# Gate-and-value layer of a two-branch block: 14 of its 32 weight blocks per half computed with seven block products instead of eight

### What is the reference?

```
xn  = layernorm(x)
out = x + [attention(xn) + xn] + ffn(xn)

attention: layernorm again, q, k, v, alpha = xn2 @ Wq, Wk, Wv, sigmoid(xn2 @ Wa + ba)   (1024 -> 512, 8 heads of 64)
           k = k / |k| per head;  S = a_t * S + k_t v_t^T;  o_t = S q_t;  o @ Wo        (512 -> 1024)
ffn:       u = silu(xn @ W1.T * w1_s) * (xn @ W2.T * w2_s)                              (1024 -> 4096, W1 and W2 ternary)
           h = gelu(u @ H1.T * h1_s);  h = gelu(h @ H2.T * h2_s)                        (4096 -> 4096, ternary)
           h @ W3.T * w3_s                                                              (4096 -> 1024)
```

### What does the change do?

For the weight blocks i = 6 to 19 (slots 12 to 39) of each half, the gate tile and the value tile for both column halves, which are a 2 x 2 block product of [W1; W2] (each cut in two along the contraction) with xn (cut in two along the contraction and along time), are made by seven products of 4 matmuls in place of eight. W1's two parts are a11 and a12, W2's are a21 and a22. VectorE makes four sums of weight blocks for every i and four sums of xn once in each half (slots 4 to 7); ScalarE copies three partial results out of PSUM for every i, and VectorE adds two of them back in. The two silus of a block now stand together in the even slot behind it. The matmul for the sums of squares of k moves from the banks `pG` to `pH`, the scores of q and k go one slot later (`QK_AFTER` 3 to 4), and the pieces of a slot stand in another order on ScalarE and VectorE. In memory, `w1b`/`w2b` sit two ring slots on, with the new sums in the two before; `wv` and `wo` have moved, `wo` is loaded at block 22, and in the second half the loads of blocks 1 and 2 and of `wv` wait for later products. The core of the diff:

```diff
+W_FIRST, W_END = 6, 20
+N_WB = W_END - W_FIRST
+N_S = N_U - 2 * N_WB
+W_ORDER = [(i - (name == "P4"), name) for i in range(W_FIRST, W_END + 1)
+           for name in ("P1", "P5", "P4", "P6", "P3", "P2", "P7")]
+W_ORDER = [(i, name) for i, name in W_ORDER if W_FIRST <= i < W_END]
+W_INDEX = {step: n + 1 for n, step in enumerate(W_ORDER)}
+N_WP = len(W_ORDER)
+def by_blocks(k):
+    return 2 * W_FIRST <= k < 2 * W_END
+def plain(k):
+    return k if k < 2 * W_FIRST else k - 2 * N_WB
...
+TX_AT = (4, 5, 6, 7)
...
-SQ_AFTER, TK_AFTER, QK_AFTER = 3, 8, 3
+SQ_AFTER, TK_AFTER, QD_AFTER, QK_AFTER = 3, 8, 3, 4
...
-    for _p in range(NIC):
-        if _k - K_AT[_p] - SQ_AFTER in (0, 1):
-            G_INDEX["sq", _p, _k - K_AT[_p] - SQ_AFTER] = len(G_INDEX)
...
+        def w_banks(i):
+            return pu[2 * (i % 2)][:, :], pu[3][:, :], pu[1][:, :]
+        def w_blocks(h, i):
+            w1, w2, s = w1b[3 * h + i % 3], w2b[3 * h + i % 3], w_sum[2 * h + i % 2]
+            return (w1[:, 0:512], w1[:, 512:1024], w2[:, 0:512], w2[:, 512:1024],
+                    s[:, 0:512], s[:, 512:1024], s[:, 1024:1536])
+        def x_block(c, ti):
+            return xn[:, :].rearrange("q (c t) -> q c t", t=TH)[:, 4 * c:4 * c + 4, ti * 512:(ti + 1) * 512]
...
             def load_u(h, i):
-                if i >= 3:
-                    gp.wait_ge(pe_u, N_U * h + U_DONE[i - 3])
+                if i - 3 in U_DONE:
+                    gp.wait_ge(pe_u, N_S * h + U_DONE[i - 3])
+                elif i >= 3:
+                    gp.wait_ge(pe_wu, N_WP * h + W_INDEX[i - 3, "P4"])
...
                 (i, ti), K = U_UNIT[k], N_U * h + k
-                if k >= 2:
+                if k == 2 * W_END:
+                    pe.wait_ge(ve_u, K - 2)
+                elif k >= 2:
                     pe.wait_ge(ve_u, K - 1)
                 for wb, ld, bank, done in ((w1b[3 * h + i % 3], u1_ld[i % 3], pu[2 * (k % 2)], pe_gate),
                                            (w2b[3 * h + i % 3], u2_ld[i % 3], pu[2 * (k % 2) + 1], pe_u)):
                     pe.wait_ge(ld, u_loads(h, i))
+                    if done is pe_u and k == 2 * W_END:
+                        block_product(h, i - 1, "P4")
+                        pe.wait_ge(ve_u, K - 1)
                     for ic in range(NDC):
                         op = pe.matmul(bank[:, :], wb[:, ic * 128:(ic + 1) * 128], cols(xn, ic, ti),
                                        start=(ic == 0), stop=(ic == NDC - 1))
                     op.then_inc(done, 1)
...
+            def block_product(h, i, name):
+                X, Y, Z = w_banks(i)
+                a11, a12, a21, a22, s1, s2, s4 = w_blocks(h, i)
+                n = N_WB * h + i - W_FIRST
+                if name == "P1":
+                    pe.wait_ge(ve_u, N_U * h + (2 * i - 1 if i == W_FIRST else 2 * i - 2))
+                    pe.wait_ge(u1_ld[i % 3], u_loads(h, i))
+                    bank, w, x = X, a11, x_block(0, 0)
+                elif name == "P5":
+                    if i > W_FIRST:
+                        pe.wait_ge(ve_c12, n)
+                    pe.wait_ge(ve_us, 4 * n + 1)
+                    pe.wait_ge(ve_tx, 4 * h + 1)
+                    bank, w, x = Z, s1, tx[0][:, :].rearrange("q (c t) -> q c t", t=512)
+                elif name == "P4":
+                    pe.wait_ge(ve_c22, n + 1)
+                    pe.wait_ge(ve_tx, 4 * h + 4)
+                    pe.wait_ge(u2_ld[i % 3], u_loads(h, i))
+                    bank, w, x = X, a22, tx[3][:, :].rearrange("q (c t) -> q c t", t=512)
+                elif name == "P6":
+                    pe.wait_ge(ac_cy, n + 1)
+                    pe.wait_ge(ve_us, 4 * n + 2)
+                    pe.wait_ge(ve_tx, 4 * h + 2)
+                    bank, w, x = X, s2, tx[1][:, :].rearrange("q (c t) -> q c t", t=512)
+                elif name == "P3":
+                    pe.wait_ge(ac_p5, n + 1)
+                    pe.wait_ge(ve_us, 4 * n + 4)
+                    bank, w, x = Z, s4, x_block(1, 1)
+                elif name == "P2":
+                    bank, w, x = Y, a12, x_block(1, 0)
+                else:
+                    pe.wait_ge(ac_cu, n + 1)
+                    pe.wait_ge(ve_us, 4 * n + 3)
+                    pe.wait_ge(ve_tx, 4 * h + 3)
+                    bank, w, x = X, a21, tx[2][:, :].rearrange("q (c t) -> q c t", t=512)
+                for ic in range(4):
+                    op = pe.matmul(bank, w[:, ic * 128:(ic + 1) * 128], x[:, ic, :],
+                                   start=(ic == 0 and name in ("P1", "P5")), stop=True,
+                                   skip_group_check=True)
+                op.then_inc(pe_wu, 1)
+            def u_first(h, k):
+                i = k // 2
+                if not by_blocks(k):
+                    gate_and_value(h, k)
+                elif k % 2 == 0:
+                    block_product(h, i, "P1")
+                    block_product(h, i, "P5")
+                else:
+                    block_product(h, i, "P3")
+                    block_product(h, i, "P2")
+            def u_second(h, k):
+                i = k // 2
+                if by_blocks(k) and k % 2 == 0:
+                    if i > W_FIRST:
+                        block_product(h, i - 1, "P4")
+                    block_product(h, i, "P6")
+                elif by_blocks(k):
+                    block_product(h, i, "P7")
...
                 for k in range(0 if h else EARLY, SLOTS):
-                    gate_and_value(h, k)
+                    u_first(h, k)
...
                         if ti in (0, 1):
-                            pe.wait_ge(ve_k2, NIC * h + p + 1)
-                            bank = pG[bank_g(h, G_INDEX["sq", p, ti])]
-                            pe.matmul(bank[:, :], e2[:, :], k2[p % 2][:, ti * 512:(ti + 1) * 512],
-                                      start=True, stop=True).then_inc(pe_pj, 1)
+                            e = NIC * h + p
+                            pe.wait_ge(ve_k2, e + 1)
+                            if e:
+                                pe.wait_ge(ac_sq, 2 * (e - 1) + ti + 1)
+                            if p == 2:
+                                pe.wait_ge(ve_pm, 2 * e)
+                            pe.matmul(pH[ti][:, :], e2[:, :], k2[p % 2][:, ti * 512:(ti + 1) * 512],
+                                      start=True, stop=True).then_inc(pe_sq, 1)
 
                     for p in range(NIC):
                         if k == K_AT[p] + TK_AFTER:
...
+                            if half == 0:
+                                pe.wait_ge(ac_sq, 2 * (NIC * h + p + 1 + (p + 1) % 2))
...
+                    u_second(h, k)
...
+            def block_sums_ahead(h, i):
+                a11, a12, a21, a22, s1, s2, s4 = w_blocks(h, i)
+                n = N_WB * h + i - W_FIRST
+                ve.wait_ge(u2_ld[i % 3], u_loads(h, i))
+                ve.tensor_tensor(s1, a21, a22, ALU.add).then_inc(ve_us, 1)
+                ve.wait_ge(u1_ld[i % 3], u_loads(h, i))
+                ve.wait_ge(ve_us, 4 * n + 1)
+                ve.tensor_tensor(s2, s1, a11, ALU.subtract).then_inc(ve_us, 1)
+            def block_sums(h, i):
+                a11, a12, a21, a22, s1, s2, s4 = w_blocks(h, i)
+                n = N_WB * h + i - W_FIRST
+                ve.tensor_tensor(a21, a11, a21, ALU.subtract).then_inc(ve_us, 1)
+                ve.wait_ge(ve_us, 4 * n + 2)
+                ve.tensor_tensor(s4, a12, s2, ALU.subtract).then_inc(ve_us, 1)
+            def block_c12(h, i):
+                X, Y, Z = w_banks(i)
+                ve.wait_ge(pe_wu, N_WP * h + W_INDEX[i, "P3"])
+                ve.wait_ge(ac_cu, N_WB * h + i - W_FIRST + 1)
+                ve.scalar_tensor_tensor(save[1][:, :], Z, 0.0, save[1][:, :], ALU.bypass,
+                                        ALU.add).then_inc(ve_c12, 1)
+            def block_out1(h, i):
+                X, Y, Z = w_banks(i)
+                n, oc = N_WB * h + i - W_FIRST, U_ORDER[i]
+                ve.wait_ge(pe_wu, N_WP * h + W_INDEX[i, "P7"])
+                ve.wait_ge(ac_p5, n + 1)
+                ve.scalar_tensor_tensor(save[0][:, :], X, 0.0, save[0][:, :], ALU.bypass,
+                                        ALU.add).then_inc(ve_c22, 1)
+                if oc == NHC - 8:
+                    ve.wait_ge(pe_pj, N_G * h + G_INDEX["v", NT128 - 1] + 1)
+                ve.wait_ge(ve_c22, n + 1)
+                ve.wait_ge(ac_si, 2 * n + 2)
+                ve.scalar_tensor_tensor(u_out(oc, 1), save[0][:, :], s2c[:, oc:oc + 1], save[1][:, :],
+                                        ALU.mult, ALU.mult).then_inc(ve_u, 1)
+            def block_out0(h, i):
+                X, Y, Z = w_banks(i)
+                oc = U_ORDER[i]
+                if h and oc < 8 and oc % 2 == 0:
+                    ve.wait_ge(out_st[oc // 2], 16 * 2 * h)
+                ve.wait_ge(pe_wu, N_WP * h + W_INDEX[i, "P4"])
+                ve.scalar_tensor_tensor(u_out(oc, 0), X, s2c[:, oc:oc + 1], w_sil[h][:, :],
```

(146 more changed lines are left out.)

### What did one profiled run look like?

The page is one execution under the profiler, slowest core; times in us unless marked ns, Lnnn a source line. Parts: engine busy times, 40 slices in busy tenths (PEclk is TensorE's granted clock), DMA queues, the critical chain, the costliest instruction groups (busy, mean ns, idle before and its releaser), DMA issues.

```text
span 2411.8 us, 30730 instructions; the slowest of 8 cores (2405.6 to 2411.8 us)
## 1 busy us (share of the span) xinstructions
PE 2361.0 (98%) x11248; PEld 1087.4 (45%) x11472; DVE 872.1 (36%) x1145; ACT 652.8 (27%) x1038; POOL 238.4 (10%) x462
## 2 busy tenths in 40 slices
PE   6999999999999999999899999999999999999998
PEld 3444444444444444444444444444444444444443
DVE  4234752222243222227532447422222522222253
ACT  4776211111111111112326751111111111111110
POOL 1111100000000000000011111000000000000000
PEclk9999999999999999999999999999999999999999
DMA  7354765555555555557974649655555555555576
GB/s 146 61 84 83 132 144 87 87 88 86 88 86 90 85 89 85 89 86 148 175 121 62 91 76 152 127 88 86 89 87 88 87 88 86 89 86 89 86 135 131
DMA packets 84961, 239.08 MB, mean 99 GB/s; under 512 B 9424, under 2 KB 9552, under 8 KB 84304
## 3 DMA queue, kind: packets, MB, share of 16 engines
q0 software_dynamic: 63936, 195.06, 50.2%
q1 hardware_dynamic: 20880, 42.03, 7.5%
HBM read 415.32 MB, written 16.78 MB: 179 GB/s over the span
## 4 chain that ended last, share of the span: by engine, by line
PE 95%; DMA 2%; DVE 1%; issue 1%; ACT 0%; SPq 0%; DVEq 0%; ACTq 0%
PE pX L756 40%; PE pZ L756 20%; PE pu L631 18%; PE pY L756 10%; PE pG L660 3%; DMA xin<-x 1%; PE pG L669 1%; DMA out<-res_t 1%; PE pH L749 1%; PE pG L749 1%; PE pT_x L598 0%; PE pH L724 0%; PE pH L733 0%; DVE xn_tile L850 0%; DVE stats L839 0%
## 5 line engine op out<-in xcount | busy, mean ns | idle before, releaser
L756 PE MATMUL pX<-region,ring 128*128 128x512 bf16 x4516 | 1023.4, 379 | 4.8
L756 PEld LDWEIGHTS pX<-region,ring 128*128 128x128 bf16 x4608 | 450.0, 98 | 543.2
L756 PE MATMUL pZ<-region,ring 128*128 128x512 bf16 x2259 | 518.9, 380 | 2.5 <-issue 0.2
L756 PEld LDWEIGHTS pZ<-region,ring 128*128 128x128 bf16 x2304 | 225.5, 98 | 273.0 <-issue 2.2
L1068 DVE TENSOR_TENSOR ring<-ring,ring 128x2048 bf16<-128x2048 bf16 x72 | 88.2, 1225 | 588.1 <-PE pY L756 588.1
L756 PE MATMUL pY<-region,ring 128*128 128x512 bf16 x1128 | 258.3, 379 | 1.3
L631 PE MATMUL pu<-xn,w1b 128*128 128x512 bf16 x990 | 241.1, 383 | 4.7 <-DVE xn L865 2.2
L631 PE MATMUL pu<-xn,w2b 128*128 128x512 bf16 x1009 | 241.0, 381 | 0.8
L1053 DVE TENSOR_TENSOR ring<-ring,ring 128x2048 bf16<-128x2048 bf16 x72 | 88.2, 1225 | 385.6 <-PE pX L756 385.6
L875 DVE SCALAR_TENSOR_TENSOR region<-pu,cv,save 128x512 bf16<-128x512 f32 x128 | 96.0, 750 | 294.5 <-ACT save L1154 195.5
L756 PEld LDWEIGHTS pY<-region,ring 128*128 128x128 bf16 x1152 | 112.5, 98 | 135.9
(11 more groups left out here) (110 smaller groups left out, 1378.0 us busy)
## 6 DMA issues: line engine op xcount, KB each, us to landing
ring<-h1t POOLq DMA_DIRECT2D x128, 512.0 KB, 6.1
ring<-h2t POOLq DMA_DIRECT2D x128, 512.0 KB, 6.1
w1b<-w1t POOLq DMA_DIRECT2D x64, 256.0 KB, 4.9
w2b<-w2t POOLq DMA_DIRECT2D x64, 256.0 KB, 5.7
ring<-w3t POOLq DMA_DIRECT2D x32, 512.0 KB, 11.0
xin<-x SPq DMA_DIRECT2D x16, 512.0 KB, 9.9
xf_t<-xf SPq DMA_DIRECT2D x32, 256.0 KB, 9.4
res<-xf_t SPq DMA_DIRECT2D x32, 256.0 KB, 10.0
```

Source lines behind the costliest of these rows:

```text
L756: op = pe.matmul(bank[:, :], w[:, kc * 128:(kc + 1) * 128], region[b][:, kc * 512:(kc + 1) * 512], start=(start and kc == 0), stop=True, s ...
```

### How long did it take before?

| | us |
|---|---|
| time before, median of 3 runs | 2409.75 (2408.61 to 2514.38) |
| profiled execution, its own time | 2413.34 |
| span of its slowest core (core 4) | 2411.8 |
| TensorE busy (matmul) | 2361.0, 98% |
| VectorE busy | 872.1, 36% |
| ScalarE busy | 652.8, 27% |
| chain that ended last: TensorE's share | 95% |
| of that, line 631 (gate and value matmuls) | 18% |

### What did the forecast say?

The prediction took TensorE to bound stage U, with ScalarE the bound for a while in the densest slots. Its sum was 2409.75 - 24 + 7 = 2392 us, range 2384 to 2407 us.

### Faster or slower?

The kernel now needs 0.57% less time.

The kernel got faster by 0.6%: the ratio to the kernel before is 0.9943, with a 95% interval of 0.9929 to 0.9956. The times are 2395.0, 2395.4 and 2396.5 us against 2408.6, 2409.8 and 2410.6 us before; the medians of all six runs, 2440.98 and 2462.49 us, hold three slow runs on either side (in those of the kernel after, one die's granted clock was 0.85 to 0.96) and are not used. So about 14 us came of the 24 us that 112 matmuls fewer are worth.

A forecast was written before the change was run, and what follows sets the result against it.

The forecast's parts named there:

- That step of the prediction: Stage U: TensorE is the bound, so 112 matmuls fewer at 0.216 us each save 24 us, all on the path.
- 6 us of new waits behind ScalarE: Densest slots of stage U, both halves: ScalarE becomes the bound for a while, estimated at 6 us of new waits.
- the stage's edges: Stage U's edges and its first weight loads: 1 us of added time.
- VectorE has room: Stage U: VectorE, busy 5.9 us in 20, fits four sums and about four operations, 0.75 us at most each, per block.
- about even: ScalarE in stage U: three copies per block, 1.7 us, against some silu table loads of 1.28 us that go.
- The strongest way to the other side: ScalarE falls behind every block; late copies cost 2.6 us in each of 28, 73 us; ends about 2459 us; chance 0.04.

### Why the time fell by 14 us and not by 24

**The main cause of the gain.** TensorE bounds stage U, and 112 of its 128 x 512 matmuls are gone, 24 us at 0.216 us each. That step of the prediction was right. With the three hindrances below taken away together, the second half's stage fell from 304.3 to 292.4 us, 11.9 us for 56 matmuls worth 12.1: seven products of four matmuls cost no more than their count.

**What was given back.** The prediction put 7 us against it, 6 us of new waits behind ScalarE and 1 us at the stage's edges; it was 10 us, 5.0 in each half. In the second half the stage took 297.2 us, and each hindrance, taken away alone, shortened it (one run each; the eight cores of the kernel after lie between 297.2 and 297.4 us, those of the run without all three between 292.4 and 292.6):

| taken away | stage U, second half, us | gain, us |
|---|---|---|
| nothing (the kernel after) | 297.2 | |
| ScalarE copies a partial result before it drains the projections' banks | 295.8 | 1.5 |
| VectorE's attention products of the last two head groups (cut to 64 or 128 of 1024 columns) | 295.2 | 2.0 |
| ScalarE's Ln and Exp on the sums of squares, with six table loads (plain copies instead) | 295.7 | 1.5 |
| all three | 292.4 | 4.8 |

The gains add up almost fully, so these three are the loss: 3.0 us by ScalarE's two and 2.0 us by VectorE's. If the first half loses in the same way, as its equal waits suggest, ScalarE's part is 6 us in the kernel, just what the prediction put there, and VectorE's is 4 us, where it had nothing; the 1 us at the edges did not show. That the 6 us agree, and that the forecast of 2392 us came within 4 us of the measured 2395.4 with them, is luck: they came by mechanisms that the prediction does not name, as told below.

**The step that failed: "VectorE has room".** It was read from the windows from 130 to 150 and from 1320 to 1340 us, chosen because ScalarE was fullest there, and the sum put waits for VectorE at nothing. In those windows that was true: VectorE rose from 5.9 to 10.6 and 14.2 us of 20 and TensorE waited next to nothing. But the projections, which fill TensorE's slots, end before the attention's last products on VectorE do (on core 0 at 1388.8 and at 1401.0 us). In the stretch from 1392 to 1404 us the slots have less for TensorE and more for VectorE: three products of k (by its norm, its decay and its last decay), q by its decay, four masks, and of the new work four weight sums, three add-backs and two outputs. VectorE was busy 10.6 of 12 us there, TensorE 9.3. The largest single hindrance lies here, not in the windows that were priced.

The chain of the kernel after, core 0, shows the stretch (start us, us, what; PE is TensorE, DVE VectorE, ACT ScalarE; `...` marks steps left out):

```profile
1389.61 1.28 ACT L1472
1390.91 0.67 ACT pH L1472
...
1392.15 0.59 ACT save L1395
...
1393.45 0.69 DVE kp_s L1152
...
1394.92 0.43 DVE w_sum L1025
...
1396.38 0.68 DVE pm_q L1126
1397.06 0.61 DVE save L1052
...
1401.58 1.29 DVE pm_q L1126 x2
...
1403.11 0.21 PE pH L843
```

It goes through both engines: a table load and Ln of ScalarE (line 1472), then its copy of the partial result (1395), late because of them, and then almost only VectorE for 10 us, until TensorE can make the next scores. So the 1.5 us of the Ln and Exp were lost by way of VectorE, too. That it is VectorE's load and not the order of its pieces there is what two runs say: with less load the stage fell by 2.0 us, while with only the first two weight sums moved to the head of their slot the wait for the sums shrank from 1.2 to 0.7 us, that for the masked scores grew from 3.3 to 4.9 us, and the stage stayed at 297.3 us. Other orders of VectorE's pieces were not tried. The Trainium skill, "Perfetto Trace Analysis", section Optimization Strategy, says that kernels can have several regimes in which "the most-contended engine changes over time"; the trace agrees: before 1392 us TensorE is the busiest engine at 11.9 of 12 us, with ScalarE at 11.2, and behind it VectorE is, at 10.6 of 12 us against TensorE's 9.3.

**ScalarE: the right engine, another mechanism.** The prediction said that ScalarE, 93 and 97% busy in the densest windows, would be the bound there, with three of the seven products, P3, P6 and P7, waiting for its copies. No wait of TensorE for one of those copies is among the waits of the kernel after; a late copy shows only in the chain above, in front of VectorE's work. The other 1.5 us come from one place in each half, the fourth slot of the new scheme, slot 15 (chain, core 0):

```profile
1282.50 0.04 ACT save L1395
...
1283.11 1.28 ACT L1443
1284.39 0.01 issue
1284.40 0.70 ACT tscp_s L1443
1285.10 0.14 issue
1285.23 1.89 PE pG L794 x8
```

The copy (1395) stands at the head of the odd slot and waits for P6; the Exp that empties a projection's bank stands behind it and needs a table load first; TensorE needs that bank. ScalarE was not full there, 12.8 of 20 us from 1280 to 1300 us (core 3): it waited for TensorE first and TensorE then for it. With the drains put first this wait was gone and the stage 1.5 us shorter. The silu table's loads did fall, from 18 to 12 in the same stretch of slots, and ScalarE's busy time from 1260 to 1410 us rose only from 105.7 to 113.4 us (core 4 before, core 3 after), near the forecast's "about even"; the loss came from the order of two pieces. The Trainium skill, "ScalarE: Activation LUTs", section What ACT_TABLE_LOAD costs, gives 1283 ns for a load and 1380 ns more for a drain, 2.66 us in all. The trace agrees on the load, 1283 ns; in the place shown it starts 0.03 us after the copy ends and the Exp 0.01 us after the load, and no such drain shows, so 1.28 us is the price here.

**The stage's edges** were put at 1 us. In the kernel after they cost nothing that can be seen: both halves got shorter by the same 7.1 us, and without the three hindrances only 0.2 us was missing. Waits for the weights of the first blocks showed only on some cores of some runs, 4.1 us at the longest; why there stays open.

**The strongest way to the other side**, a loss of 2.6 us in every block, did not come: the waits stand in a few of the 14 blocks of each half.

### What carries over to other kernels?

Price an addition to a helper engine in the stretch where that engine has most to do while the bounding engine has least, slot by slot; the window in which another engine is fullest says nothing on it, and a mean over the stage even less. A piece that only copies, put at the head of a slot where it waits for the bounding engine, also delays everything behind it on its own engine: what frees a bank that the bounding engine needs goes first. Where an engine is full, moving pieces about only moves the wait; taking work off it is what counts.

### What did the runs show of the hardware that was not expected?

A short wait can cost more than its length. With ScalarE's drains and VectorE's weight sums both moved, TensorE waited once for 2.0 us at the end of a stretch in which it was busy 8.8 of 12 us (core 2), and on five of the eight cores the granted clock then fell for a few us to the lower of its two levels (1.2 GHz; 0.55 in the mean of 3 us). A core on which it did not fall ran the stage in 295.8 us, one on which it fell in 297.4: 1.6 us, as much as the move had gained. In the kernel after, whose longest wait there is 1.0 us, no core showed this in the second half's stage. But the length of the wait does not decide it alone: with only the weight sums moved, TensorE had the same longest wait of 2.0 us at the end of a stretch in which it was busy 8.7 of 12 us (core 0), and the clock fell on none of the eight cores there. What made the difference stays open.
